# Softmax denominators by sixteen products of 64 columns in place of eight of 128

**Profiler page.** The page is one execution under the profiler, slowest core; times in us unless marked ns, Lnnn a source line. Parts: engine busy times, 40 slices in busy tenths (PEclk is TensorE's granted clock), DMA queues, the critical chain, the costliest instruction groups (busy, mean ns, idle before and its releaser), DMA issues.

```text
span 450.0 us, 18171 instructions
## 1 busy us (share of the span) xinstructions
PE 422.4 (94%) x7712; PEld 314.3 (70%) x7712; DVE 320.5 (71%) x578; ACT 276.4 (61%) x644; POOL 266.8 (59%) x260
## 2 busy tenths in 40 slices
PE   4799999999999999999999999999999999999982
PEld 1576777777687776867777777777768677776750
DVE  6545677767777876776777677777767767785865
ACT  8566575757557574755757475575747567575540
POOL 3252666574676746557665745767566656746670
PEclk9999999999999999999999999999999999999995
DMA  6642444656455475555445555464756436454212
GB/s 216 237 166 87 136 172 140 217 171 194 170 151 188 133 239 167 183 182 190 155 150 218 170 192 166 128 213 144 233 165 208 160 82 249 143 189 153 99 71 93
DMA packets 29383, 75.60 MB, mean 168 GB/s; under 512 B 4408, under 2 KB 8632, under 8 KB 29304
## 3 DMA queue, kind: packets, MB, share of 16 engines
q1 hardware_dynamic: 29304, 74.46, 49.4%
HBM read 51.70 MB, written 10.42 MB: 138 GB/s over the span
## 4 chain that ended last, share of the span: by engine, by line
PE 86%; DVE 6%; issue 3%; ACT 2%; DMA 2%; POOLq 0%; POOL 0%; DVEq 0%
PE sc L922 14%; PE pv L944 8%; PE sc L930 7%; PE misc L818 7%; PE dn L955 7%; PE misc L828 6%; PE misc L853 6%; PE misc L875 6%; PE misc L819 5%; PE misc L820 5%; PE mx L912 3%; PE mx L908 3%; DVE Vz L686 2%; PE misc L837 2%; PE misc L834 1%
## 5 line engine op out<-in xcount | busy, mean ns | idle before, releaser
L399 POOL TENSOR_TENSOR mex<-nmx,i2b 128x512 bf16<-128x512 bf16 x128 | 132.5, 1056 | 112.8 <-DVE nmx L701 112.8
L536 ACT ACTIVATE PT<-sc,nb 128x256 f32<-128x256 f32 x256 | 109.2, 475 | 105.4 <-PE sc L930 105.0
L701 DVE TENSOR_REDUCE nmx<-mx 128x8 bf16<-128x512 f32 x128 | 82.3, 684 | 22.5 <-PE mx L912 22.1
L922 PE MATMUL sc<-Qz,ks 64*64 64x128 f32 x2048 | 71.3, 275 | 1.6 <-DVE nmx L701 1.5
L922 PEld LDWEIGHTS sc<-Qz,ks 64*64 64x64 f32 x2048 | 55.6, 132 | 14.4 <-issue 14.4
L412 POOL TENSOR_TENSOR Odl<-On,Odh 128x512 fp32r<-128x512 f32 x30 | 41.0, 1366 | 28.6 <-DVE Odh L730 28.6
L944 PEld LDWEIGHTS pv<-PT,Vz 128*32 128x32 f32 x2048 | 31.6, 109 | 22.4 <-ACT PT L536 12.1
L944 PE MATMUL pv<-PT,Vz 128*32 128x64 f32 x2048 | 42.2, 222 | 0.5 <-ACT PT L536 0.5
L407 POOL TENSOR_TENSOR R<-R,Y 128x512 f32<-128x512 f32 x30 | 38.2, 1274 | 5.6 <-DVE R L612 5.6
L281 POOL TENSOR_TENSOR Gl<-G,Gh 128x512 fp32r<-128x512 f32 x30 | 37.4, 1268 | 6.7 <-DVE Gh L737 6.7
L955 PE MATMUL dn<-PT,third 128*32 128x128 f32 x1024 | 40.4, 274 | 0.3 <-issue 0.2
(11 more groups left out here) (110 smaller groups left out, 804.2 us busy)
## 6 DMA issues: line engine op xcount, KB each, us to landing
G<-g_in SPq DMA_DIRECT2D x16, 512.0 KB, 4.3
XT<-xT_in SPq DMA_DIRECT2D x16, 512.0 KB, 5.4
GT<-gT_in SPq DMA_DIRECT2D x16, 512.0 KB, 6.9
Qz<-qs SPq DMA_DIRECT2D x64, 128.0 KB, 3.1
X<-x_in SPq DMA_DIRECT2D x16, 512.0 KB, 3.5
maskb<-mask_in SPq DMA_DIRECT2D x16, 512.0 KB, 4.6
rbs<-kept SPq DMA_DIRECT2D x31, 256.0 KB
y_out<-R SPq DMA_DIRECT2D x15, 512.0 KB, 5.2
```

Source lines behind the costliest of these rows:

```text
L399: nc.gpsimd.tensor_tensor(mex[:, n % 2, r], nmx[:, n % 2, r, :, None].to_broadcast([C, 2 * HR, CH]), i2b[:, None, :].to_broadcast([C, 2 * ...
L536: nc.scalar.activation(PT[:, n % 2, c].rearrange("p (r a) q -> p r (a q)", r=RG), SC[:, :, C * c:C * c + C], ACT.Exp, bias=nb[:, col:col + ...
L701: nc.vector.tensor_reduce(nmx[:, n % 2, r, :], MX[r][:].rearrange("p (h k) -> p h k", k=CH), AX_X, ALU.max, negate=True).then_inc(mx_taken, 1)
L922: pe.matmul(SC[o, r, C * c:C * c + C], ks[k, par, tokens(s, c)], slots(Qz[par][k, :, tokens(s, c)], e), start=(c == 0), stop=False, skip_g ...
```

**Timings so far.**

| what | value |
|---|---|
| median of 3 runs | 450.27 us (448.56 to 450.3) |
| the profiled execution's own time, and its span | 451.84 us, 450.0 us |
| busy: TensorE, VectorE, ScalarE, GpSimd | 422.4, 320.5, 276.4, 266.8 us |
| weight loads of TensorE (beside its products) | 314.3 us |
| matrix products (records) | 7712 |
| mean granted clock of TensorE | 0.989 |

**Computes.**

```python
scores = jnp.einsum('bnqhd,bnkhd->bnhqk', qh, kh) * scale
scores = scores + jnp.where(km[:, :, None, None, :] > 0, 0.0, NEG)
attn = jax.nn.softmax(scores, axis=-1)
out = jnp.einsum('bnhqk,bnkhd->bnqhd', attn, vh).reshape(N, T, C)
out = out @ W_out.T + b_out
out = out.transpose(0, 2, 1) * masks
```

**Modification.** With NP = 8, the eight chunks of half a batch each get a product of their own, where before two neighbouring chunks shared one of 128 columns; the denominators of a head then lie in eight rows of 64 columns in place of four rows of 128. `gather` and `scatter`, constants that the host makes, grow from 128 and 512 columns to 256 and 1024.

```diff
--- before.py
+++ after.py
@@ -36,7 +36,8 @@
 END = ["wo0", "rb1", "wo1"]
 OUTS = {"V0": 2, "V1": 2}
 FIRST = 3 * C + 2 * D + CH + 2 * CH + HR + 5
-THIRD = C + 4 * C + 4
+NP = HALF // CH
+THIRD = NP * 2 * D + NP * C + 4
 
 
 def names_of(b):
@@ -80,9 +81,9 @@
         WV = second[:, 6:8, :]
         ident, offb = second[:, 8, :], second[:, 9, :]
         third = sb("third", [C, THIRD])
-        gather = third[:, 0:C].rearrange("p (n m) -> p n m", n=4)
-        lower = third[:, 5 * C:5 * C + 1]
-        scatter = sb("scatter", [C, 4, C], F32R)
+        gather = third[:, 0:NP * 2 * D].rearrange("p (n m) -> p n m", n=NP)
+        lower = third[:, THIRD - 4:THIRD - 3]
+        scatter = sb("scatter", [C, NP, C], F32R)
         WO = sb("WO", [C, C])
         WOh, WOl = sb("WOh", [C, C], F32R), sb("WOl", [C, C], F32R)
         bo = sb("bo", [C, 1])
@@ -120,10 +121,10 @@
         mex = sb("mex", [C, 2, RG, 2 * CQ, CH], BF16)
         bones = sb("bones", [C, 2, CH], BF16)
         PT = sb("PT", [C, 2, CQ, HP, CH])
-        rc = sb("rc", [C, 2, 2 * CH])
+        rc = sb("rc", [C, 2, CH])
         rbs = sb("rbs", [C, 2, HALF])
-        kept = nc.dram_tensor("kept", (2 * C, 2 * CH), F32, kind="Internal").ap()
-        rch, rcs = sb("rch", [C, 2 * CH], F32R), sb("rcs", [C, 2 * CH], F32R)
+        kept = nc.dram_tensor("kept", (2 * C, CH), F32, kind="Internal").ap()
+        rch, rcs = sb("rch", [C, CH], F32R), sb("rcs", [C, CH], F32R)
         On = sb("On", [C, 2, HALF])
         Odh, Odl = sb("Odh", [C, 2, HALF], F32R), sb("Odl", [C, 2, HALF], F32R)
         R = sb("R", [C, T])
@@ -704,7 +705,7 @@
             def recips(at, j):
 
                 past(dve, pv_done, at, NQ, 0, 2 * j + 2)
-                nc.vector.reciprocal(rc[:, j], DN[:, 0:2 * CH]).then_inc(rden_done, 1)
+                nc.vector.reciprocal(rc[:, j], DN[:, 0:CH]).then_inc(rden_done, 1)
 
             def last_recips():
                 dve.wait_ge(rden_done, 2 * B)
@@ -744,7 +745,7 @@
                     split_g(dve, at, 1)
                     dve.wait_ge(consts_in, 32)
                     dve.tensor_scalar(nb[:], nb[:], 0.0, NEG, ALU.is_le, ALU.mult).then_inc(setup, 1)
-                    dve.tensor_copy(scatter[:], third[:, C:5 * C].rearrange("p (n m) -> p n m", n=4)).then_inc(setup, 1)
+                    dve.tensor_copy(scatter[:], third[:, NP * 2 * D:THIRD - 4].rearrange("p (n m) -> p n m", n=NP)).then_inc(setup, 1)
                     dve.wait_ge(setup_pool, 2)
                     dve.wait_ge(zeroed_dve, 1)
                     spread_first()
@@ -949,19 +950,19 @@
                         wait_spread(pe, q_spread, then[0])
                     if has_front(then[0]) or then[1] + 1 < NQ:
                         may_max(*ahead(*then))
-                for pp in range(2):
-                    part = (2 * s + pp) % 4
+                for c in range(CQ):
+                    part = (CQ * s + c) % NP
                     for h in range(HP):
-                        ins = pe.matmul(DN[32 * h:32 * h + 32, 0:2 * CH], gather[:, part], PT[:, n % 2, 2 * pp:2 * pp + 2, h],
-                                        start=(part == 0), stop=(part == 3), tile_position=(0, 32 * h))
+                        ins = pe.matmul(DN[32 * h:32 * h + 32, 0:CH], gather[:, part], PT[:, n % 2, c, h],
+                                        start=(part == 0), stop=(part == NP - 1), tile_position=(0, 32 * h))
                 ins.then_inc(pv_done, 1)
 
             def broadcast(at, j, body_at):
 
                 dst = put(pe, body_at, f"rb{j}")
                 pe.wait_ge(rc_split, 1)
-                for part in range(4):
-                    ins = pe.matmul(dst[:, C * part:C * part + C], scatter[:, part], rcs[:], start=(part == 0), stop=True,
+                for part in range(NP):
+                    ins = pe.matmul(dst[:, CH * part:CH * part + CH], scatter[:, part], rcs[:], start=(part == 0), stop=True,
                                     skip_group_check=True)
                 ins.then_inc(ready_sem(body_at, f"rb{j}"), 1)
 
@@ -1042,16 +1043,16 @@
 
     mask_rows = mask.reshape(B, NC, CH).transpose(2, 0, 1).reshape(CH, B * NC)
 
-    gather = np.zeros((2, CH, 4, 2, 4, 4), np.float32)
-    scatter = np.zeros((4, 2, 4, 4, 4, 4, 2, D), np.float32)
-    for part in range(4):
+    gather = np.zeros((2, CH, NP, 2, D // NP, NP), np.float32)
+    scatter = np.zeros((HP, 2, D // NP, NP, NP, HP, 2, D), np.float32)
+    for part in range(NP):
         for e in range(2):
             gather[e, :, part, e, :, part] = 1.0
             for h in range(HP):
                 scatter[h, e, 0:2, part, part, h, e] = 1.0
-    gather, scatter = gather.reshape(C, C), scatter.reshape(C, 4 * C)
+    gather, scatter = gather.reshape(C, NP * 2 * D), scatter.reshape(C, NP * C)
     own = (row[:, None] % HR == np.arange(HR)[None, :]).astype(np.float32)
-    lower = np.repeat(-(row[:, None] // 4 % 4 == 1).astype(np.float32), 4, axis=1)
+    lower = np.repeat(-(row[:, None] // NP % 2 == 1).astype(np.float32), 4, axis=1)
 
     arrays = {
         "x_in": x, "g_in": g, "xT_in": x.transpose(0, 2, 1), "gT_in": g.transpose(0, 2, 1), "mask_in": mask,
```

**Effect.** The edit cost 2.4% of the run time.

The kernel after takes 460.62 us (median of 4 runs, 458.44 to 463.12), the kernel before 449.54 us (448.56 to 450.3): a ratio of 1.0243, 95% interval 1.020 to 1.0286, slower by some 11 us. The profiled executions differ by 6.6 us, 456.6 us against 450.0 us of span (458.44 us against 451.84 us by their own times); the profiled one was the fastest of the four after, so the profiles show only part of the 11 us.

The account below looks back on a forecast made before the run. The prediction took TensorE, busy 94% of the span, to bound the kernel where the change acts. It summed 450.3 + 1.0 (denominators) - 0.6 (end reciprocals) + 0.3 (broadcast products) to 451.0 us, between 449.0 and 455.0.

Parts of the forecast that it names:

- the price of the doubled denominator instructions on TensorE: Denominators on TensorE: doubled weight loads and instructions for the same columns cost 0 to 2 us, 1 us likeliest.
- The slow side: TensorE's sequencer lags on a second burst of 32 short pairs: 0.14 us in each of 64 groups, 459 us; slower: chance 0.28.
- no reciprocal was waited for: Inside the batches TensorE waits for no reciprocal; each falls from 950 to some 500 ns, about 15 us of VectorE's time.
- TensorE's wait for the split reciprocals: At the kernel's end, where TensorE stands 2.0 us for the split reciprocals: 0.6 us back.
- the broadcast products: At the kernel's end, eight broadcast products in place of four: 0.3 us lost.
- The larger constant at the start: At the start, about 0.3 MB more, in a stretch set by ScalarE's zeroing and evictions: costs nothing.

**Why the prediction missed.**

**The main cause.** The change makes the kernel slower (449.54 to 460.62 us) because it adds 2,056 instructions to TensorE's stream, 13%, for the same columns. The stream reaches the engine in blocks of 256 instructions over the same DMA engines as the data, and the packet with the next block starts only about when the present one begins, or later. With more instructions for the same work a block lasts less long (median 6.76 us before, 6.29 us after; the shortest 4.9 and 4.2 us), and in the stops of after the next block took up to 6.9 us from the start of the present one: up to 4.1 us until its packet starts, 0.9 to 1.8 us to land, 1.3 to 1.6 us until its first instruction runs. Each time the block is late, the engine that bounds the kernel stands: ten stops in the profile of after, 10.8 us from start to start with 7.1 us of idle time in them, and five in that of before, 3.0 us with 1.3 us. The idle time alone is 5.8 us of the 6.6 us by which the two spans differ. The experiments carry this. With the products split alone the kernel took 465.0 us; with everything else of the change alone 449.2 us. The split products are not slower in themselves: before, after and with the products split alone, a group of denominators takes 0.55 or 0.56 us (median of 64) to the next start. With 1.5 MB a batch less data traffic, the changed kernel took 451.6 us, and the kernel before 449.1 us: 9.0 us less and 1.8 us less.

The Trainium skill, "Runtime: NRT & Kernel Launch", section "Instruction fetch mechanics", says that an engine's instructions are refilled in blocks of 16 KiB, 256 instructions, through a DMA queue that the sequencer drives itself while it executes the current block. The trace agrees: 1.13 MB in 69 packets are 16.4 KB each, and all ten stops lie 256 n instructions apart. The same section calls the cost of crossing a block's edge "mostly hidden"; here the ten stops hold 7.1 us of idle time in one execution, and the measurement decides.

**The step that failed** is the price of the doubled denominator instructions on TensorE, put at "0 to 2 us", "1 us as the likeliest"; the whole change cost some 11 us, and with these products split alone the loss was at least as large. It priced instructions by the distance between starts in one undisturbed group, and that reading was right (0.55 us before, 0.56 us after, 0.6 us over 64 groups). It left out a price that no group shows: what the stream costs to bring. It counted "doubles their weight loads and instructions" and gave the bringing of them no term. The profile of before had the signs: 61 packets in the instruction queue for one engine's 15,730 instructions, and two single "issue" waits of TensorE that nothing releases, of 1.0 and 0.2 us.

**The slow side** was forecast at 459 us with a chance of 0.28, by a sequencer that would not keep up with a second burst of short products, 0.14 us in every group. The time came within 2 us of that by luck, as the mechanism is another: a group of denominators costs 0.01 us more and not 0.14 us, and the loss is in single stops, most of them in lines far from the denominators.

**The other terms held.** Inside the batches no reciprocal was waited for; each fell from 950 to 552 ns (some 500 forecast), 12.8 us of VectorE's time in all (15 forecast), and it bought nothing. At the end, TensorE's wait for the split reciprocals fell from 2.0 to 1.3 us, while the broadcast products went from 0.63 to 1.05 us. These rows of after show that end:

```profile
443.95 0.56 DVE L708 RECIPROCAL rc<-dn 128x64 f32<-128x64 f32 x1 [3.07 <-PE dn L956]
444.55 0.20 DVE L712 CAST rch<-rc 128x64 fp32r<-128x64 f32 x1
444.78 0.28 DVE L714 SCALAR_TENSOR_TENSOR rcs<-rch,third,rc 128x64 fp32r<-128x64 f32 x1
...
445.21 1.05 PE L965 MATMUL misc<-rcs,scatter 128*128 128x64 f32 x8 [1.32 <-DVE rcs L714]
```

From the start of the last denominators to the end of the span it was 13.6 us before and 13.3 us after: 0.3 us back, as forecast. The larger constant at the start cost nothing: the first denominators lie at 26.8 us before, at 26.7 us after.

**A second, smaller loss: the clock.** Its link to the late blocks is argued, not shown. TensorE's chain of waits after (start us, us, what), behind the stop at 402.74:

```profile
402.74 1.44 issue
...
406.57 1.01 PE pv L945 x32
407.59 0.85 PE dn L956 x32
408.44 1.39 PE sc L923 x32
409.83 0.22 PE mx L909 x4
```

and the windows there (us, then busy us and instructions of PE, PEld, DVE, ACT, POOL, then granted clock, DMA share, GB/s):

```profile
400.00:405.00 5.00, 3.56 (x61) 2.89 (x51) 2.07 (x4) 1.92 (x6) 2.04 (x2) 1.00 0.90 339
405.00:410.00 5.00, 4.73 (x118) 3.99 (x119) 3.25 (x9) 3.84 (x10) 1.27 (x1) 0.66 0.12 44
```

After that stop, with TensorE busy 3.56 of 5 us, the granted clock was 0.66 on average over the next window; the trace has it at the lower of the two levels, 1.2 GHz, for 3.4 us. The same outputs, denominators and scores take 1.01, 0.85 and 1.39 us where 0.58, 0.45 and 1.03 us are the rule: 1.2 us more. In the kernel with the products split alone this came twice; the kernel before kept the upper level until its tail. These three falls came within 1.6 us of the end of a stop with 1.4 to 2.7 us of idle time, so a late block may cost more than its own stop; but none followed the longest stop of after, the one at 321 us, and no run separates the two.

**What stays open.** The medians lie 11.1 us apart and the profiled spans 6.6 us; that the rest, too, is late blocks is likely but not shown, as no slower execution of the changed kernel was profiled. Open, too, is why the products alone came out at 465.0 us and the whole change at 460.6 us; the intervals of their ratios overlap (1.0241 to 1.0381, 1.020 to 1.0286). And it is open what decides which blocks come late. With 28 instructions a group added to the bias and shift products ahead of the softmax, in place of 32 in the denominators, the kernel took 455.7 us, 5.4 us more than the kernel before, and its profile has stops of 4.0 us, only 1.0 us more. There the split products themselves cost some 3 us (0.05 us a group), so most of that loss need not be late blocks.

**What to carry to other kernels.**

Splitting a product at an equal number of columns is not free even if the distance between starts does not move. Where an engine is busy over 90% and runs thousands of short instructions, count its instructions, divide by 256, and set the time of a block against the refill: here 6.3 to 6.8 us a block, and up to 6.9 us (once, in the kernel before, 8.2 us) until the next block ran, under this traffic. Look for single "issue" waits of the bounding engine in lines that have nothing in common; if they lie whole blocks apart in its order, the remedies are fewer instructions or less data traffic, and two runs that cross the two (long and short stream, much and little traffic) show it.

**What the runs showed of the hardware.**

- TensorE's look-ahead was one block: in every stop of the list the block that the engine stood for is the one whose packet started after the edge before. From landing to the first instruction behind a stop it was 1.2 to 1.6 us over all seven profiles, even where TensorE was already standing when the packet landed (1.46 us at 321.86).
- The refill starts later under data traffic. From a block's edge to the start of its packet the median was 0.7 us in the kernel before with little traffic, 1.4 us with all of it, and 5.8 us in one case. Which of the transfers delay it most was not separated: two kinds were taken out together.
- 16 products of 64 columns in four column tiles (32 records) ran in the time of 8 of 128 (medians of 0.56 and 0.55 us between starts), weight loads included.
- The kernel before also loses to late blocks: five stops, 3.0 us from start to start with 1.3 us of idle time in them. With the traffic taken out its profile had none, and its median fell by 1.8 us (450.91 to 449.1 us).
